# A two-layer graph network on one core: SyncE's order in the self stage, zeroing in the last pass, and 16-bit products beside PE's own in two stages

## Chip, cores and metric

One core of a Trainium2 chip runs the whole program. The metric is the device time of one execution in microseconds, the median of several runs. The engines are PE (TensorE), VectorE (DVE), ScalarE (ACT), GpSimd (POOL) and SyncE (SP); each works through its own list of instructions in order and waits on semaphores. SyncE computes nothing: it issues DMAs.

## The reference

```python
def _L0(x, edge_src, edge_dst, edge_weight):          # 50000 nodes, 50000 edges, 64 features
    def step(h, _):
        msgs = h[edge_src] * edge_weight[:, None]
        agg = jax.ops.segment_sum(msgs, edge_dst, num_segments=N_NODES)
        return (1.0 - ALPHA) * agg + ALPHA * x, None
    return jax.lax.scan(step, x, None, length=10)[0]

def _mlp(x, layers):                                  # 64 or 96 -> 128 -> 64
    for W, b, g, beta in layers:
        x = _layernorm(jax.nn.relu(x @ W + b), g, beta)
    return x

def _L1(nodes, edges, senders, receivers, eps, ...):
    h_nodes = _mlp(nodes, self_layers)
    msg_in = jnp.concatenate([nodes[s], e], axis=-1)  # both directions of every edge
    messages = _mlp(msg_in, msg_layers)
    aggr = jax.ops.segment_sum(messages, r, num_segments=N_NODES)
    return _mlp(h_nodes + eps * h_nodes + aggr, node_layers)

x = _layernorm(x + _L0(x, src, dst, edge_weight))
x = _layernorm(x + _L1(x, edge_attr_32, src, dst, ...))
```

## The kernel before

Nodes and edges lie in grids of 128 partitions by T = 392 columns. The edges are sorted by destination, so a segment sum is a running sum along a partition, restarted where the destination changes.

**Passes.** The ten steps of the first layer are ten passes over the edge grid, numbered 0 to 9, in 14 groups of 28 columns. In each, GpSimd gathers rows of 128 edges with one indirect DMA a column (L682 in pass 0, L689 later), VectorE scales them and scans (L1167), and SyncE stores the sums (L433). A pass ends in `end_of_pass`: GpSimd waits for all stores and for a carry from one partition to the next, and adds it in memory (L699). Beside pass 0, VectorE and PE build tables with 16-bit products of 128x392 (L1616, and L1644 with L1645, which go on in pass 1); ScalarE's queue copies the input, loads columns for those tables, and per group writes zeros over a part of the two tables `agg_g` (L832), into which GpSimd later adds messages. The first such add waits for all 28 of these DMAs (`zeroed`). After pass 0 GpSimd gathers `tail_row` (L724), read by one gather after pass 9 (L734). Passes 2 to 8 also carry small products, with loads and stores by ScalarE's queue; in pass 9 ScalarE scales the sums that are stored (L875).

**Message stage.** 98 rounds of 512 edges in both directions go through the first MLP.

**Self stage** (`self_round`, 49 rounds of 1024 nodes). SyncE loads a list of indices (L560), GpSimd gathers eight times 128 rows of 128 numbers by it (L777), and VectorE adds the input's row (L1497). The sum is normalised to x1, stored (L567), and goes through the second MLP; its result is stored as self row (L574). The other half of each gathered row, the node's message sum, is stored too (L570). SyncE's order in a round r is: list r, input r, x1 of r-1, message sums of r, self rows of r-6. Buffers are double.

**Node stage** (`node_round`, 49 rounds). SyncE loads message sums, self rows and the two tables of the other direction (the second is added by GpSimd, L785); VectorE adds them up (L1537, L1543); then the third MLP, the residual and the last normalisation (L1550 to L1579), and the output's store.

All MLPs share their code. On PE a round runs transposes (L1723 or L1731), the second layer of the round before (L1750), the first layer of this one (L1743), and a product with a column of 1/128 that gives the mean of the squared hidden values (L1757). The operands are 32-bit, and the program issues each 32-bit product as two. ScalarE makes the hidden values (L905), their squares (L910) and all square roots; VectorE the rest, in an order written out by hand. `rounds` unrolls the first rounds and loops the others in pairs. The eighth bank of PSUM, `ps[7]`, holds column sums in the message stage and is not read after it. `hi_iota` and `lo_iota` are 16-bit constants, 0 to 127 and 0 to 391 in each partition.

Of the kernel before, what the change touches and what calls it, by code (L numbers as in the profile page):

```python
# [7 lines left out]
D = 64  # L8
DE = 32
H = 128  # L10
P = 128
T = 392
# [4 lines left out]
U = 28  # L17
# [15 lines left out]
Q = 4  # L33
# [21 lines left out]
def build_program(nc, A, out):  # L55
# [47 lines left out]
    with ctx:  # L103
# [285 lines left out]
        def _(sp):  # L389
# [166 lines left out]
            def self_round(r, b):  # L556
                if live(r, NROUNDS):
                    if later(r, 2):
                        sp.wait_ge(e_gathered[b], 8 * NS * Q * (r - b))
                    sp.dma_start(e_idx[b][:, :], line(first_of)[:, nodes(r)]).then_inc(e_idx_loaded[b], 16)  # L560
                    if later(r, 2):
                        sp.wait_ge(ln_step, LN * (ROUNDS + r - 2) + 1)
                    sp.dma_start(e_agg[b], xp_g[:, nodes(r), :]).then_inc(self_loaded[b], 16)
                y = r - 1
                if live(y, NROUNDS):
                    sp.wait_ge(ln_step, LN * (ROUNDS + y + 1))
                    sp.dma_start(x1_g[:, nodes(y), :], e_x[1 - b]).then_inc(x1_stored[1 - b], 16)  # L567
                if live(r, NROUNDS):
                    sp.wait_ge(e_gathered[b], 8 * NS * Q * (r - b + 2))
                    sp.dma_start(nsum_g[:, nodes(r), :], e_got[b][:, :, D:2 * D]).then_inc(sums_kept[b], 16)  # L570
                y = r - 6
                if live(y, NROUNDS):
                    sp.wait_ge(out_ready, SELF[0] + NS * (y + 1))
                    sp.dma_start(self_g[:, nodes(y), :], e_y[b]).then_inc(self_stored[b], 16)  # L574

            rounds(sp, NROUNDS, LEAD_N, S_TAIL, self_round)
            for b in range(2):
# [71 lines left out]
        def _(pool):  # L649
# [69 lines left out]
            for b in range(2):  # L719
                pool.wait_ge(src_stored[b], 16 * PAIRS)  # L720
            pool.wait_ge(copied, 16 * (5 + 5 + 4))
            end_of_pass(0, run_sums[0][:, :])
            pool.wait_ge(node_rows_written, 32)
            pool.indirect_dma_start(tail_row[:, :], None, node_rows[:, :],  # L724
                                    OFF(ap=dst_t[:, T - 1:T], axis=0)).then_inc(tail_got, 16)

            def one_step(s, source, target):
                one_pass(run_sums[source][:, :], s)
                end_of_pass(s, run_sums[target][:, :])

            per_step(pool, one_step)
# [58 lines left out]
        def _(act):  # L790
# [26 lines left out]
            for g in range(GROUPS):  # L817
                for k in range(2 * g, 2 * g + 2):
                    if k < X_PARTS:
                        act.dma_start(xp[k * step:(k + 1) * step, :], A["x"][k * step:(k + 1) * step, :]).then_inc(x_copied, 16)  # L820
                if g == 1:
                    act.wait_ge(prep_ps, 2)
                    nc.scalar.activation(src_hi_t[:, 0:3, :], ps[1][:, 0:3 * P].rearrange("p (k n) -> p k n", n=P), ACT.Copy).then_inc(hi_t_ready, 1)
                    nc.scalar.activation(src_hi_t[0:T - 3 * P, 3, :], ps[1][0:T - 3 * P, 3 * P:4 * P], ACT.Copy).then_inc(hi_t_ready, 1)
                if g >= HIST_GROUPS:
                    act.wait_ge(hi_rows_written, 64)
                    upto = min(LOOK_0 * (g + 1 - HIST_GROUPS) * U // LOOK_SLOT, LOOK_0) // LOOK + 2
                    for c in range(look, upto):
                        load_look(c)
                    look = upto  # L830
                for h in range(2):
                    act.dma_start(agg_g[h][:, g * U:(g + 1) * U, :], zeros[:, :].unsqueeze(1).to_broadcast([P, U, D])).then_inc(zeroed, 16)  # L832
                act.wait_ge(scaled, CHUNKS * (g + 1))
            for c in range(look, LOOKS):
                load_look(c)
# [31 lines left out]
            s = K_STEPS - 1  # L867
            for g in range(GROUPS):
                b = g % 2
                for c in range(CHUNKS):  # L870
                    act.wait_ge(scanned, T * s + U * g + CH * (c + 1))
                    if g >= 2:
                        act.wait_ge(sums_stored[b][c], 16 * (PAIRS * s + g // 2))
                    for t in range(c * CH, (c + 1) * CH):
                        ins = nc.scalar.activation(ends[b][:, t, :], sums[b][:, t, :], ACT.Copy, scale=end9[:, g * U + t:g * U + t + 1])  # L875
                    ins.then_inc(masked, 1)
# [729 lines left out]
        def _(pe):  # L1606
# [128 lines left out]
            def hidden(net, x, b):  # L1735
                for s, m, n in items(net, x):
# [5 lines left out]
                        weights, rows_t = w0[m][s * D:(s + 1) * D, :], xt[0][s * D:(s + 1) * D, :]  # L1742
                    M(bank(s, b)[:, :], weights, rows_t, start=True, stop=True).then_inc(h_done, 1)  # L1743

            def second_layer(net, x, b):

                for s, m, n in items(net, x):
                    pe.wait_ge(ht_ready, n)
                    for t in range(Q):
                        M(output(s, b)[:, t, 0:D + 1], ht[b][s][:, t * P:(t + 1) * P], wc[m][:, :], start=True, stop=True)  # L1750

            def hidden_squares(net, x, b):

                for s, m, n in items(net, x):
                    pe.wait_ge(sq_ready, n)
                    for t in range(Q):
                        ins = M(output(s, b)[:, t, D + 1:D + 2], sq[b][s][:, t * P:(t + 1) * P], mean_h[:, :], start=True, stop=True)  # L1757
                    ins.then_inc(q_done, 1)

# [73 lines left out]
```

## Time and profile before

| | us |
|---|---|
| time, median of 3 runs (7915.66 to 7918.96) | 7916.84 |
| time of the profiled execution | 7929.32 |
| its span | 7927.5 |
| POOL busy | 5317.2 (67%) |
| DVE busy | 4871.5 (61%) |
| PE busy | 3193.7 (40%) |
| ACT busy | 1225.5 (15%) |
| mean granted TensorE clock | 0.541 |

The shares are means over stages with different limits, so they are read by stretch: passes 0 to 9 run to 5126 us, the message stage from there to about 6515, the self stage to 7304 and its drain to 7349, the node stage from 7351 to the end. The granted clock is a share of full speed: 1.00 is 2.4 GHz, 0.50 is 1.2 GHz, and a value between is a stretch that had both.

### The profile page before, as it was taken

What the parts mean: (1) busy time and instruction counts of PE and PEld (TensorE: products, weight loads), DVE (VectorE), ACT (ScalarE), POOL (GpSimd) and SP (SyncE); (2) the same over time, 40 slices, a digit from 0 to 9 for tenths busy, and PEclk for the clock granted to TensorE, in tenths of its full rate; (3) what the DMA queues carried; (4) which work ended last, traced back from release to release, by engine and by line L of the source; (5) the groups of instructions that cost most, each with busy time, mean ns of one, the idle gap of its engine ahead of it and who ended that gap; (6) DMA issues with size and microseconds to landing.
All of it is one profiled execution on the core that took longest, in us unless ns stands there. A gap on an engine that the chain in (4) does not pass through costs nothing. (4 is left out here: it accounts for less than half of the span.)

```text
span 7927.5 us, 110742 instructions
## 1 busy us (share of the span) xinstructions
PE 3193.7 (40%) x12596; PEld 2280.0 (29%) x12596; DVE 4871.5 (61%) x14883; ACT 1225.5 (15%) x3141; POOL 5317.2 (67%) x5181
## 2 busy tenths in 40 slices
PE   6643201111111111111111121188777765666787
PEld 1110001111111111111111111166666654555676
DVE  8866545445455454554545456588888864555788
ACT  0000000000000000000000012144444432333444
POOL 7767777777777777777777777768888874444000
PEclk7655555555555555555555555566666665555555
DMA  5653233333333333433333422244444433333554
GB/s 164 189 138 66 57 69 82 83 79 84 76 80 86 75 85 76 85 83 78 79 78 83 84 57 53 59 80 78 77 77 77 79 55 91 99 97 90 136 141 116
DMA packets 1240095, 697.94 MB, mean 88 GB/s; under 512 B 836746, under 2 KB 1101930, under 8 KB 1239268
## 3 DMA queue, kind: packets, MB, share of 16 engines
q0 software_dynamic: 215680, 193.40, 17.1%
q1 hardware_dynamic: 576559, 340.12, 14.7%
q10 hardware_dynamic: 447478, 161.13, 8.7%
q14 instruction: 354, 2.90, 0.1%
q8 instruction: 24, 0.39, 0.0%
HBM read 409.09 MB, written 304.10 MB: 90 GB/s over the span
## 5 line engine op out<-in xcount | busy, mean ns | idle before, releaser
L689 POOL DMA_INDIRECT got<-run_sums,idx x3528 | 3385.5, 960 | 1094.5 <-issue 1078.8
L1251 DVE TENSOR_TENSOR got<-got,weight 128x256 f32<-128x256 f32 x882 | 376.1, 426 | 1491.6 <-DMA got<-run_sums,idx 1490.4
L1167 DVE SCALAR_TENSOR_TENSOR sums<-sums,same,got 128x64 f32<-128x64 f32 x3528 | 1007.6, 286 | 396.7 <-DVE got L1253 38.9
L1680 PE MATMUL ps<-first_row_t 128*128 128x64 f32 x784 | 269.9, 448 | 1663.8 <-DVE first_row_t L1146 1661.7
L875 ACT ACTIVATE late<-sums,end 128x64 f32<-128x64 f32 x392 | 104.2, 336 | 4941.5 <-DVE sums L1167 4941.5
L1680 PE MATMUL ps<-late,first_row_t 128*128 128x64 f32 x784 | 270.0, 448 | 1314.8 <-DVE first_row_t L1146 1309.4
L757 POOL DMA_INDIRECT aggr_src<-xw,m_add x392 | 643.4, 1641 | 140.1 <-issue 91.0
L1680 PEld LDWEIGHTS ps<-first_row_t 128*128 128x128 f32 x784 | 196.2, 311 | 1737.4 <-DVE first_row_t L1146 1735.1
L1757 PEld LDWEIGHTS ps<-mean_h,xw 128*128 128x128 f32 x3136 | 608.3, 297 | 146.9 <-issue 146.9
L777 POOL DMA_INDIRECT xw<-totals,e_idx x392 | 374.7, 956 | 410.8 <-DMA e_idx<-first_of 256.7
L1757 PE MATMUL ps<-mean_h,xw 128*128 128x1 f32 x3136 | 616.6, 327 | 0.0
L1680 PEld LDWEIGHTS ps<-late,first_row_t 128*128 128x128 f32 x784 | 196.3, 311 | 1388.5 <-DVE first_row_t L1146 1382.7
L747 POOL DMA_INDIRECT xw<-run_sums,m_src x392 | 448.1, 1143 | 143.5 <-issue 118.0
L682 POOL DMA_INDIRECT got<-in_x,first_row_t x392 | 399.8, 1020 | 136.4 <-issue 117.7
L1253 DVE TENSOR_TENSOR got<-got,xw 128x256 f32<-128x256 f32 x882 | 375.5, 426 | 118.4 <-DVE got L1251 6.7
L785 POOL DMA_DIRECT2D xw<-aggr_src x49 | 42.0, 856 | 525.7 <-DMA xw<-aggr_src 514.9
L1743 PE MATMUL ps<-xw,w_msg 96*128 96x512 f32 x392 | 283.6, 863 | 202.0 <-DVE xw L1349 198.4
L1644 PE MATMUL ps<-row_table,late 128*128 128x392 f16 x392 | 187.9, 479 | 390.1 <-DVE late L1116 383.7
L1154 DVE SCALAR_TENSOR_TENSOR step_sum<-step_sum,step_keep,ps 128x64 f32<-128x64 f32 x784 | 219.4, 280 | 147.8 <-PE ps L1680 84.3
L1750 PE MATMUL ps<-wc_msg,xw 128*128 128x65 f32 x1568 | 231.0, 310 | 64.9 <-ACT xw L905 64.9
L1691 PE MATMUL ps<-ident,src_slot 128*128 128x128 f32 x392 | 103.8, 429 | 376.6 <-DVE src_slot L1226 362.7
L1750 PEld LDWEIGHTS ps<-wc_msg,xw 128*128 128x128 f32 x1568 | 227.7, 230 | 76.6 <-ACT xw L905 76.6
(248 smaller groups left out, 7314.5 us busy)
## 6 DMA issues: line engine op xcount, KB each, us to landing
run_sums<-sums SPq DMA_DIRECT2D x882, 128.0 KB, 2.3
got<-run_sums,idx POOLq DMA_INDIRECT x3528
aggr_src<-zeros ACTq DMA_DIRECT2D x28, 896.0 KB
step_dst<-dst_vals ACTq DMA_DIRECT2D x392, 64.0 KB
late<-dst_vals ACTq DMA_DIRECT2D x392, 64.0 KB
dst_x<-step_sum ACTq DMA_DIRECT2D x784, 32.0 KB
totals<-xw SPq DMA_DIRECT2D x196, 128.0 KB, 2.0
src_x<-got SPq DMA_DIRECT2D x14, 896.0 KB, 6.0
```

The source lines that it names most:

```text
L682: pool.indirect_dma_start(got[g % 2][:, t, :], None, A["x"][:, :], OFF(ap=first_row_t[:, g * U + t:g * U + t + 1], axis=0)).then_inc(gathe ...
L689: pool.indirect_dma_start(got[b][:, t, :], None, table, OFF(ap=idx[b][:, t:t + 1], axis=0)).then_inc(gathered[b][t // CH], 16)
L747: pool.indirect_dma_start(x_in[b][:, t, :], None, run_sums[LAST][:, :], OFF(ap=m_src[b][:, t:t + 1], axis=0)).then_inc(m_got[b], 16)
L757: pool.indirect_dma_start(aggr_src[t % 2][:, :], OFF(ap=m_add[o][:, t:t + 1], axis=0), dsum[o][:, t, :], None, compute_op=ALU.add).then_in ...
L777: pool.indirect_dma_start(e_got[b][:, t, :], None, totals[:, :], OFF(ap=e_idx[b][:, t:t + 1], axis=0)).then_inc(e_gathered[b], 16)
L1167: V.scalar_tensor_tensor(sums[b][:, t, :], prev, same[:, ds(g * U + t, 1)], rows_s[:, t - c * CH, :], ALU.mult, ALU.add).then_inc(scanned, 1)
L1251: V.tensor_tensor(rows_c, rows_c, bc(step_weight[:, at], D), ALU.mult).then_inc(scaled, 1)
L1253: V.tensor_tensor(rows_c, rows_c, xw[:, at, :], ALU.add).then_inc(scaled, 1)
L1680: M(ps_step[h % 2], step_hot[h % 2], step_x[h], start=True, stop=True).then_inc(step_mm, 1)
L1743: M(bank(s, b)[:, :], weights, rows_t, start=True, stop=True).then_inc(h_done, 1)
L1750: M(output(s, b)[:, t, 0:D + 1], ht[b][s][:, t * P:(t + 1) * P], wc[m][:, :], start=True, stop=True)
L1757: ins = M(output(s, b)[:, t, D + 1:D + 2], sq[b][s][:, t * P:(t + 1) * P], mean_h[:, :], start=True, stop=True)
```

## The change

Four edits. In the self stage SyncE's round is put in another order: list r, x1 of r-2 (one round later than before), input r (whose own wait goes; the wait of the x1 store covers it), self rows of r-6, and last the message sums of r-1 (one round later). The zeroing DMAs of ScalarE's queue move from the groups of pass 0 to the groups of pass 9. The gather of `tail_row` moves from between passes 0 and 1 to the end of pass 1. And in the self and node stages PE gets, after each second-layer product and before each product with the column of 1/128, a product of the two 16-bit constants into `ps[7]`, which nothing reads: 16 in a round.

```diff
--- before.py
+++ after.py
@@ -558,20 +558,20 @@
                     if later(r, 2):
                         sp.wait_ge(e_gathered[b], 8 * NS * Q * (r - b))
                     sp.dma_start(e_idx[b][:, :], line(first_of)[:, nodes(r)]).then_inc(e_idx_loaded[b], 16)
-                    if later(r, 2):
-                        sp.wait_ge(ln_step, LN * (ROUNDS + r - 2) + 1)
-                    sp.dma_start(e_agg[b], xp_g[:, nodes(r), :]).then_inc(self_loaded[b], 16)
-                y = r - 1
+                y = r - 2
                 if live(y, NROUNDS):
                     sp.wait_ge(ln_step, LN * (ROUNDS + y + 1))
-                    sp.dma_start(x1_g[:, nodes(y), :], e_x[1 - b]).then_inc(x1_stored[1 - b], 16)
+                    sp.dma_start(x1_g[:, nodes(y), :], e_x[b]).then_inc(x1_stored[b], 16)
                 if live(r, NROUNDS):
-                    sp.wait_ge(e_gathered[b], 8 * NS * Q * (r - b + 2))
-                    sp.dma_start(nsum_g[:, nodes(r), :], e_got[b][:, :, D:2 * D]).then_inc(sums_kept[b], 16)
+                    sp.dma_start(e_agg[b], xp_g[:, nodes(r), :]).then_inc(self_loaded[b], 16)
                 y = r - 6
                 if live(y, NROUNDS):
                     sp.wait_ge(out_ready, SELF[0] + NS * (y + 1))
                     sp.dma_start(self_g[:, nodes(y), :], e_y[b]).then_inc(self_stored[b], 16)
+                y = r - 1
+                if live(y, NROUNDS):
+                    sp.wait_ge(e_gathered[1 - b], 8 * NS * Q * (y - (1 - b) + 2))
+                    sp.dma_start(nsum_g[:, nodes(y), :], e_got[1 - b][:, :, D:2 * D]).then_inc(sums_kept[1 - b], 16)
 
             rounds(sp, NROUNDS, LEAD_N, S_TAIL, self_round)
             for b in range(2):
@@ -720,12 +720,13 @@
                 pool.wait_ge(src_stored[b], 16 * PAIRS)
             pool.wait_ge(copied, 16 * (5 + 5 + 4))
             end_of_pass(0, run_sums[0][:, :])
-            pool.wait_ge(node_rows_written, 32)
-            pool.indirect_dma_start(tail_row[:, :], None, node_rows[:, :],
-                                    OFF(ap=dst_t[:, T - 1:T], axis=0)).then_inc(tail_got, 16)
 
             def one_step(s, source, target):
                 one_pass(run_sums[source][:, :], s)
+                if isinstance(s, int) and s == 1:
+                    pool.wait_ge(node_rows_written, 32)
+                    pool.indirect_dma_start(tail_row[:, :], None, node_rows[:, :],
+                                            OFF(ap=dst_t[:, T - 1:T], axis=0)).then_inc(tail_got, 16)
                 end_of_pass(s, run_sums[target][:, :])
 
             per_step(pool, one_step)
@@ -828,8 +829,6 @@
                     for c in range(look, upto):
                         load_look(c)
                     look = upto
-                for h in range(2):
-                    act.dma_start(agg_g[h][:, g * U:(g + 1) * U, :], zeros[:, :].unsqueeze(1).to_broadcast([P, U, D])).then_inc(zeroed, 16)
                 act.wait_ge(scaled, CHUNKS * (g + 1))
             for c in range(look, LOOKS):
                 load_look(c)
@@ -867,6 +866,8 @@
             s = K_STEPS - 1
             for g in range(GROUPS):
                 b = g % 2
+                for h in range(2):
+                    act.dma_start(agg_g[h][:, g * U:(g + 1) * U, :], zeros[:, :].unsqueeze(1).to_broadcast([P, U, D])).then_inc(zeroed, 16)
                 for c in range(CHUNKS):
                     act.wait_ge(scanned, T * s + U * g + CH * (c + 1))
                     if g >= 2:
@@ -1742,18 +1743,25 @@
                         weights, rows_t = w0[m][s * D:(s + 1) * D, :], xt[0][s * D:(s + 1) * D, :]
                     M(bank(s, b)[:, :], weights, rows_t, start=True, stop=True).then_inc(h_done, 1)
 
+            def dense(net):
+
+                if net is not MSG:
+                    M(ps[7][:, 0:T], hi_iota[:, :], lo_iota[:, :], start=True, stop=True)
+
             def second_layer(net, x, b):
 
                 for s, m, n in items(net, x):
                     pe.wait_ge(ht_ready, n)
                     for t in range(Q):
                         M(output(s, b)[:, t, 0:D + 1], ht[b][s][:, t * P:(t + 1) * P], wc[m][:, :], start=True, stop=True)
+                        dense(net)
 
             def hidden_squares(net, x, b):
 
                 for s, m, n in items(net, x):
                     pe.wait_ge(sq_ready, n)
                     for t in range(Q):
+                        dense(net)
                         ins = M(output(s, b)[:, t, D + 1:D + 2], sq[b][s][:, t * P:(t + 1) * P], mean_h[:, :], start=True, stop=True)
                     ins.then_inc(q_done, 1)
 
```

## Rows read from the trace of the kernel before

**Rows 1.** Busy time by stretch: length, PE, PEld, DVE, ACT, POOL, clock, DMA, GB/s.

```profile
5200.00:6400.00 1200.00, 951.25 (x4928) 797.82 (x4927) 1016.02 (x2640) 532.43 (x1320) 977.89 (x699) 0.69 0.49 77
6531.00:7304.00 773.00, 488.01 (x1846) 390.07 (x1846) 416.52 (x910) 242.81 (x595) 367.07 (x384) 0.50 0.37 96
7359.00:7886.00 527.00, 468.92 (x1886) 387.11 (x1886) 453.02 (x1002) 251.58 (x603) 40.09 (x47) 0.50 0.53 139
```

**Rows 2.** Timeline of one self round: start, length, engine, line, operation, [idle before].

```profile
7013.86 0.69 DVE L1497 SCALAR_TENSOR_TENSOR xw<-xw 128x512 f32<-128x512 f32 x1 [3.94 <-DMA xw<-totals,e_idx]
...
7015.33 0.36 SPq L560 DMA_DIRECT2D e_idx<-first_of  x1
...
7018.23 3.68 PE L1750 MATMUL ps<-wc_self,xw 128*128 128x65 f32 x16 [2.87 <-ACT xw L905]
7018.25 0.94 POOL L777 DMA_INDIRECT xw<-totals,e_idx  x1 [6.21 <-DMA e_idx<-first_of]
...
7025.07 0.68 DVE L1354 TENSOR_TENSOR xw<-xw,c_self 128x512 f32<-128x512 f32 x1
...
7027.53 0.94 POOL L777 DMA_INDIRECT xw<-totals,e_idx  x1 [0.31 <-issue]
...
7030.63 0.69 DVE L1497 SCALAR_TENSOR_TENSOR xw<-xw 128x512 f32<-128x512 f32 x1 [4.87 <-DMA xw<-totals,e_idx]
...
7031.67 0.35 SPq L560 DMA_DIRECT2D e_idx<-first_of  x1
```

**Rows 3.** One line's instructions: duration min/median/max in ns, first and last start.

```profile
L1497 DVE SCALAR_TENSOR_TENSOR xw<-xw x49: 691/692/694, 6531.0 to 7304.2; 128x512 f32<-128x512 f32 x49
...
L1537 DVE TENSOR_TENSOR xw<-xw x49: 679/683/693, 7359.6 to 7886.4; 128x512 f32<-128x512 f32 x49
```

**Rows 4.** Timeline of PE early in pass 1, at clock 0.50 (columns as before).

```profile
558.29 0.53 PE L1644 MATMUL ps<-row_table,late 128*128 128x392 f16 x1
558.62 0.53 PE L1645 MATMUL ps<-row_table,late 128*128 128x392 f16 x1
```

**Rows 5.** Groups of instructions: busy us, mean ns of one, idle before.

```profile
L689 POOL DMA_INDIRECT got<-run_sums,idx x3528 | 3385.5, 960 | 1094.5 <-issue 1078.8 <-DVE sums L1167 8.5 <-DMA run_sums<-carry,fix_row 5.1
...
L682 POOL DMA_INDIRECT got<-in_x,first_row_t x392 | 399.8, 1020 | 136.4 <-issue 117.7 <-DVE sums L1167 11.5 <-DVE first_row_t L1023 7.3
...
L1644 PEld LDWEIGHTS ps<-row_table,late 128*128 128x128 f16 x392 | 40.7, 104 | 629.4 <-DVE late L1116 569.5 <-issue 53.4 <-DVE row_table L1100 6.3
```

**Rows 6.** Busy time by stretch, pass 0 and message stage (columns as in rows 1).

```profile
120.00:250.00 130.00, 110.15 (x254) 26.22 (x253) 129.18 (x617) 0.00 (x0) 93.87 (x89) 0.50 0.51 140
270.00:340.00 70.00, 48.35 (x152) 9.33 (x152) 67.90 (x255) 0.00 (x0) 53.23 (x56) 0.76 0.83 233
5433.00:5442.00 9.00, 9.00 (x44) 8.66 (x42) 7.43 (x20) 5.51 (x14) 7.16 (x7) 0.50 0.40 69
5443.00:5449.00 6.00, 6.00 (x45) 5.04 (x45) 5.55 (x14) 0.63 (x1) 4.78 (x5) 1.00 0.41 48
```

**Rows 7.** Timeline of one node round.

```profile
7618.05 0.69 DVE L1543 TENSOR_TENSOR xw<-xw 128x512 f32<-128x512 f32 x1
...
7618.87 1.11 PE L1731 MATMUL ps<-ident,xw 128*128 128x128 f32 x4 [1.29 <-DVE xw L1543]
...
7621.04 0.20 DVE L1375 RECIPROCAL xw<-xw 128x8 f32<-128x8 f32 x1 [0.90 <-ACT xw L939]
```

**Rows 8.** Timeline of the ends of pass 0 and of pass 8.

```profile
542.34 8.53 ACTq L832 DMA_DIRECT2D aggr_src<-zeros  x2
...
557.15 1.62 POOL L699 DMA_INDIRECT run_sums<-carry,fix_row  x1 [16.05 <-issue]
568.13 1.00 POOL L724 DMA_INDIRECT tail_row<-node_rows,dst_t  x1 [9.36 <-DMA run_sums<-carry,fix_row]
...
4625.64 1.62 POOL L699 DMA_INDIRECT run_sums<-carry,fix_row  x1 [7.41 <-issue]
4629.74 0.98 POOL L689 DMA_INDIRECT got<-run_sums,idx  x1 [2.48 <-DMA run_sums<-carry,fix_row]
```

## The prediction

> **What bounds the kernel now.** I read the table of stages first, because the change touches three separate places. In the message stage (5200 to 6400 us) VectorE is busy 1016 of 1200 us at a granted TensorE clock of 0.69; in the self stage nothing is near full, VectorE 416.5 and PE 488.0 of 773 us; in the node stage VectorE has 453.0 and PE 468.9 of 527 us; both of the last two stand at clock 0.50, the 1.2 GHz level, throughout [rows 1]. So the node stage is nearly full and the self stage waits for something.
>
> What it waits for stands in the timeline of one self round [rows 2]. SyncE loads the list of indices (L560) at 7015.33; the first of GpSimd's eight gathers (L777) starts 2.92 us later; the eighth starts at 7027.53 and takes 0.94; VectorE's L1497, which reads the gathered rows, starts at 7030.63 after an idle 4.87 us; the next list goes out only at 7031.67. List, gathers, landing, list: 16.34 us in a ring, because SyncE issues the store of sums (L570) of a round, which waits for that round's gathers, before the next list. The stage confirms it: 49 runs of L1497 from 6531.0 to 7304.2, so 773.2 / 48 = **16.11 us a round** [rows 3]. The node stage goes by the same reading at (7886.4 - 7359.6) / 48 = **10.98 us a round** [rows 3].
>
> **SyncE's order.** The store of sums moves one round later, to the end of the next round; list r+1 then waits only for gathers r-1, so it lands while gathers r run. GpSimd's floor becomes its own eight gathers: 9.28 us from the first start to the eighth, and another 9.28 / 7 to the next first, 10.6 us (one of these gathers was a long one, so this is high) [rows 2]. VectorE is later than that. From L1497 at 7013.86 to the start of L1354 at 7025.07, plus 0.6 for that one in the pipeline, is 11.8 us of ordered work, the waits for ScalarE in it included; what then follows, 4.87 us, is the wait that goes [rows 2]. So **11.8 us a round**, VectorE's order with ScalarE.
>
> Do the other moved steps stay under cover? The store of x1 (L567) waits for a row scale (L1324) that VectorE's order puts between L1497 and L1354, as before, but now SyncE comes to it a round later, behind the list; the load of xp stands behind it. L1354 starts 11.2 us after L1497 [rows 2], so both are out by then, and the L1497 that reads them is the one after the next, at 23.6 us. The store of self rows waits for L1391, which runs right behind L1497, and so holds the store of sums and the next list to about 2 us after L1497. The list then lands about 5 us after L1497 of round r-2, gathers of round r take 10.6 and some 2 to land, and L1497 of round r is due at 23.6: 6 us of slack. All five issues remain five issues. That cover is gone if a round falls below about 9 us, which VectorE does not allow. First rounds gain a little more and the drain is unchanged; I count neither. Sum: 48 x (16.11 - 11.8) = **-206 us**, bounds 10.6 us (GpSimd alone, -264) and 14 us (a new wait of 2 us in every round, -101).
>
> **The 16-bit products.** 16 a round in the self and in the node stage, 128x392, written to a bank that no one reads then. Products of this size, back to back at the low clock, start 0.33 us apart [rows 4], and their weight load takes 0.104 [rows 5]. The nearest rows bound what one adds. If loads pass beneath products, the long product covers the 32-bit load behind it, which now sets a spacing of 3.68 / 16 = 0.23 [rows 2]: 0.33 + 0.104 - 0.23 = 0.204, or 3.3 us a round. If nothing is covered, 0.33 + 0.104 = 0.43, or 6.9 us. I take the first, since the rows of products 0.33 apart leave no room for a load of 0.104 between them (392 columns at 1.2 GHz alone are 0.327). The Trainium skill ("TensorE: Matmul & The Clock Gate", Part 3, "The mechanism") states that weight loads overlap products in flight only on different row groups; these products use all rows, so by that rule the sum would be the dearer one. The trace disagrees for 16-bit loads [rows 4], and shows none of a 32-bit load behind a 16-bit product.
>
> PE has 488.0 / 48 = 10.2 us a round in the self stage and 468.9 / 48 = 9.8 in the node stage [rows 1]. At the low clock these become 13.5 and 13.1, over the 11.8 and 11.0 that VectorE allows. At the full clock, 2.4 GHz, PE's work is half as long, about 6.7. So everything hangs on the granted clock. For a rise: in pass zero 152 products of this size in 70 us brought 0.76 [rows 6]; in the message stage PE worked without a gap at 0.50 from 5433 to 5442, ending in transposes and second-layer products, and then had 1.00 from 5443 to 5449 [rows 6]. Against: 254 such products in 130 us, one at a time behind VectorE, stayed at 0.50 [rows 6]. Here, at the low clock, PE would have no gap at all through transposes, second layer and first layer, with long products among them. So I expect it to rise once in each round or two and to fall in the gaps where PE waits for VectorE, as in the message stage, at a mean of 0.65 to 0.9. At the message stage's 0.69, 38% of the time at full clock does 55% of the work: 13.5 x 0.45 + 6.7 x 0.55 = 9.8 us, under both of VectorE's rounds. The products then cost nothing, hidden behind VectorE.
>
> What do they bring? In the self stage nothing on VectorE's order waits for PE, 0. In the node stage each round VectorE idles 0.90 us at L1375, behind ScalarE's steps behind four transposes (L1731) that start as soon as L1543 ends [rows 7]. They take 1.11 us at the low clock [rows 7], so about 0.5 less at the full one; 49 x 0.5 = 24 us if always, and I take a third for the clock that alternates: **-8 us**, bounds -24 and +24 (as much later, where the preceding products delay them).
>
> **Zeroing and the tail gather.** The 28 zeroing DMAs leave pass zero. Inside it I take 0: VectorE is full there (129 of 130 us at 120 to 250 [rows 6]), and the gathers' mean of 1020 ns against 960 in later passes [rows 5], 392 x 0.06 = 24 us, also goes with VectorE's 16-bit work beside it, which stays; bounds -24 and 0. At its end there is a price to see: two zeroing DMAs take 8.53 us to issue, and GpSimd's carry add (L699) starts 16.05 us after the last gather, where pass eight has 7.41; the next GpSimd instruction waits 9.36 us behind it, against 2.48 [rows 8]. That is 8.6 + 6.9 = 15.5 us; part is the large store of src_x and small table writes, which stay, so I take -11, and -1 for the tail gather (1.00 us, which now runs before an end of pass where GpSimd waits 7 us anyway; its reader comes after pass nine). In pass nine the zeroing lands beside a path with a spare group of buffers; but ScalarE reaches its first pair just as pass eight ends, so I add +3, bounds 0 and 8.6 (the difference of the two carry adds). Sum **-9 us**.
>
> **Rivals.** (1) The clock stays at 0.50, loads hidden: PE sets both stages, 48 x (13.5 - 16.11) + 48 x (13.1 - 10.98) - 9 = -32 us, 7885 as median. For: both stages have 0.50 in every row, and sparse products did not lift it. Against: the rows with 0.76 and 1.00. (2) **Slower**: the clock stays and loads are not covered. PE needs 17.1 and 16.7 us, +48 + 275 - 9 = +314, 8231. It decides where the products add more than 3.6 us a round at a clock that does not rise: there the node stage has used up the self stage's gain. The Trainium skill's rule named above leads here. (3) SyncE's new order puts a wait where I see slack, 14 us a round: -101 - 8 - 9 = -118, 7799. The likely place is the list behind the store of self rows. (4) The zeroing at the end of pass eight costs its whole 8.6 and pass zero gives nothing; that changes the sum by some 20 us only and lies within the range.
>
> **How the numbers follow.** -206 - 8 - 9 = -223 us. The profiled execution takes 7929.3 (span 7927.5), so 7706; it is 12.5 above the median of the three runs shown, so **7694** as median. Chances: forecast 0.80; (1) 0.06; (2) 0.05; (3) 0.09. Range 7640 (a self round of 11.2, node -24, no cost at pass eight) to 7800 (rival 3). What this kernel's measurement can tell from no change is about 0.2%, 16 us: faster 0.91, same 0.04 (rival 1 with products a little dearer than I take them), slower 0.05.
>
> **What would show it.** L1497 about 11.8 us apart and no wait of GpSimd for the list longer than 2 us; SyncE waiting most at the store of self rows or of x1; the granted clock of both last stages between 0.6 and 0.95, L1375's wait in the node stage between 0.4 and 0.9; L699 after pass zero 8 to 10 us behind the last gather. Wrong if clock 0.50 stands in these stages with PE busy over 95% (rivals 1 and 2, apart by a node round of 13 or 17 us), or if L1497 still waits for gathers.

## The result and the profile after

| | before | after |
|---|---|---|
| time, median of 4 runs each, us | 7917.90 | 7684.94 (7684.01 to 7689.83) |
| ratio to before, 95% interval | | 0.9707 [0.9690, 0.9723] |
| profiled execution, us | 7929.3 | 7685.0 |
| its span, us | 7927.5 | 7683.2 |

The new time is 9 us below the 7694 of the forecast. Lines of the changed kernel are mostly one higher than before: the row addition of the self stage is L1498, the gather L778, the node stage's first addition L1538, the transposes L1732, the added product L1749, second layer L1756, products with 1/128 L1765. In SyncE's self round the list keeps L560; x1 is L564, the input L566, the self rows L570, the sums L574.

First the table of stretches (length, PE, PEld, DVE, ACT, POOL, clock, DMA, GB/s), which answers [rows 1] and adds two self rounds one behind the other:

```profile
5200.00:6400.00 1200.00, 956.91 (x4916) 799.43 (x4915) 1014.43 (x2638) 533.33 (x1320) 984.36 (x704) 0.68 0.49 77
6530.00:7073.00 543.00, 440.78 (x2555) 369.76 (x2556) 404.36 (x899) 241.28 (x590) 419.56 (x372) 0.77 0.53 133
7126.00:7641.00 515.00, 406.47 (x2640) 353.55 (x2640) 452.96 (x1001) 248.17 (x603) 40.01 (x47) 0.81 0.54 142
...
6600.00:6611.50 11.50, 9.97 (x65) 8.76 (x64) 8.91 (x20) 4.77 (x11) 9.06 (x9) 0.80 0.54 132
6611.50:6623.00 11.50, 10.99 (x48) 8.99 (x47) 8.80 (x20) 5.33 (x13) 9.06 (x9) 0.50 0.56 142
```

The message stage is as it was. The self stage, from its first row addition to its last, is 557.4 us instead of 773.2 (the stretch above leaves out its first rounds), and the clock of the last two stages is 0.77 and 0.81 instead of 0.50, made of rounds at the low level and rounds mostly at the high one.

Then the two lines that count rounds, as in [rows 3] (one line's instructions):

```profile
L1498 DVE SCALAR_TENSOR_TENSOR xw<-xw x49: 680/687/709, 6515.7 to 7073.1; 128x512 f32<-128x512 f32 x49
...
L1538 DVE TENSOR_TENSOR xw<-xw x49: 683/687/693, 7126.8 to 7641.9; 128x512 f32<-128x512 f32 x49
```

A self round is 557.4 / 48 = 11.61 us (16.11 before), a node round 515.1 / 48 = 10.73 us (10.98 before). With [rows 3] these two rows place the whole difference of the spans. All that comes before the first self row is 6531.0 - 6515.7 = 15.3 us shorter, the self rounds 773.2 - 557.4 = 215.8, the step to the node stage 1.7, the node rounds 526.8 - 515.1 = 11.7, and the end 0.2 longer: 244.3 us.

The timeline of one self round, beside [rows 2]:

```profile
6802.81 0.69 DVE L1498 SCALAR_TENSOR_TENSOR xw<-xw 128x512 f32<-128x512 f32 x1
...
6804.28 0.33 SPq L570 DMA_DIRECT2D self_out<-xw  x1
6804.72 0.38 SPq L574 DMA_DIRECT2D node_sums<-xw  x1
6805.65 0.36 SPq L560 DMA_DIRECT2D e_idx<-first_of  x1
...
6807.61 0.94 POOL L778 DMA_INDIRECT xw<-totals,e_idx  x1 [0.30 <-issue]
6808.85 0.94 POOL L778 DMA_INDIRECT xw<-totals,e_idx  x1 [0.30 <-DMA e_idx<-first_of]
...
6809.05 0.20 DVE L1321 RECIPROCAL xw<-xw 128x8 f32<-128x8 f32 x1 [1.69 <-ACT xw L888]
...
6809.52 0.53 PE L1749 MATMUL ps<-lo_iota,hi_iota 128*128 128x392 f16 x1
...
6810.16 0.53 PE L1749 MATMUL ps<-lo_iota,hi_iota 128*128 128x392 f16 x1
...
6810.73 0.33 SPq L564 DMA_DIRECT2D x<-xw  x1
...
6812.07 0.33 PE L1749 MATMUL ps<-lo_iota,hi_iota 128*128 128x392 f16 x1
...
6812.40 0.33 PE L1749 MATMUL ps<-lo_iota,hi_iota 128*128 128x392 f16 x1
...
6814.49 0.69 DVE L1498 SCALAR_TENSOR_TENSOR xw<-xw 128x512 f32<-128x512 f32 x1
```

L1498 no longer waits for gathers. The list goes out at 6805.65 and the first gather that uses it starts at 6808.85 after the 0.30 us that lie between any two gathers. VectorE's longest wait in the round is now 1.69 us, for ScalarE's L888. The last PE rows are an added product with one second-layer product in between: 0.645 us apart at the low clock (6809.52 to 6810.16, and the same again to 6810.81), 0.33 at the full one.

The waits of the self stage, by engine (engine and line, what it waited for: us in total, times, longest):

```profile
SPq L564 <- DVE xw L1325: 210.3, 47, 6.2
SPq L570 <- DVE xw L1392: 184.6, 43, 4.6
SPq L574 <- DMA xw<-totals,e_idx: 11.4, 3, 4.5
...
POOL xw L778 <- DMA e_idx<-first_of: 7.3, 24, 0.3
...
DVE xw L1321 <- ACT xw L888: 77.9, 46, 1.7
...
DVE xw L1332 <- ACT xw L917: 16.7, 44, 0.4
DVE xw L1498 <- DMA xw<-totals,e_idx: 11.9, 3, 5.5
```

SyncE waits at the x1 store and at the self rows, and GpSimd's wait for the list, 6.21 us in the round of [rows 2], is never over 0.3.

Last, the ends of pass 0 and of pass 8, as [rows 8] (timeline):

```profile
552.38 1.62 POOL L699 DMA_INDIRECT run_sums<-carry,fix_row  x1 [10.20 <-issue]
556.50 1.00 POOL L689 DMA_INDIRECT got<-run_sums,idx  x1 [2.49 <-DMA run_sums<-carry,fix_row]
...
4607.70 1.62 POOL L699 DMA_INDIRECT run_sums<-carry,fix_row  x1 [9.00 <-issue]
4612.28 0.98 POOL L689 DMA_INDIRECT got<-run_sums,idx  x1 [2.95 <-DMA run_sums<-carry,fix_row]
```

At the end of pass 0, L699 waits 5.85 us less, the next GpSimd instruction 6.87 less, and the tail gather with its 0.31 is gone: 14.0 us. At the end of pass 8 the two waits grow by 1.59 and 0.47: 2.1 us back.

### The profile page after: what moved, and what is told of

Its sections match the earlier page's. It is cut to its first block and busy times, and to the rows that moved or that the text cites. A ratio compares the mean times of both kernels' runs of the same rounds, so it can differ in the third digit from the quotient of the medians.

```text
span 7683.2 us, 113838 instructions
## 1 busy us (share of the span) xinstructions
PE 3085.7 (40%) x14164; PEld 2224.7 (29%) x14164; DVE 4866.2 (63%) x14883; ACT 1224.5 (16%) x3141; POOL 5373.5 (70%) x5181
## 3 DMA queue, kind: packets, MB, share of 16 engines
q1 hardware_dynamic: 576559, 340.12, 15.3%
## 5 line engine op out<-in xcount | busy, mean ns | idle before, releaser
L1749 PE MATMUL ps<-lo_iota,hi_iota 128*128 128x392 f16 x1568 | 596.0, 389 | 0.0
L1765 PEld LDWEIGHTS ps<-mean_h,xw 128*128 128x128 f32 x3136 | 552.4, 239 | 2.1 <-issue 2.0
L778 POOL DMA_INDIRECT xw<-totals,e_idx x392 | 439.6, 1121 | 127.4 <-issue 115.8
L1765 PE MATMUL ps<-mean_h,xw 128*128 128x1 f32 x3136 | 507.2, 261 | 0.0
L1749 PEld LDWEIGHTS ps<-lo_iota,hi_iota 128*128 128x128 f16 x1568 | 305.1, 195 | 87.8 <-issue 87.8
L1756 PE MATMUL ps<-wc_msg,xw 128*128 128x65 f32 x1568 | 233.0, 312 | 68.1 <-ACT xw L906 68.1
```

The lines of the kernel that those rows point to most:

```text
L778: pool.indirect_dma_start(e_got[b][:, t, :], None, totals[:, :], OFF(ap=e_idx[b][:, t:t + 1], axis=0)).then_inc(e_gathered[b], 16)
L1749: M(ps[7][:, 0:T], hi_iota[:, :], lo_iota[:, :], start=True, stop=True)
```

## Experiments

In each text on record "theory" is the prediction's reasoning or what followed from the runs before it. Ratios are to the kernel before, measured on the same chip; its median there was 7923.5 or 7923.6 for the first eight and 7922.0 for the last four, and 7917.9 beside the changed kernel. The same kernel so differs by up to 6 us from one of these sets to another, and runs of different sets are compared by what each gains over the kernel before of its own set: 233.0 us for the changed kernel.

### One part at a time

**SyncE's order alone.** The first hunk of the change (SyncE's `self_round`), nothing else:

```diff
-                    sp.dma_start(nsum_g[:, nodes(r), :], e_got[b][:, :, D:2 * D]).then_inc(sums_kept[b], 16)
...
+                y = r - 1
...
+                    sp.dma_start(nsum_g[:, nodes(y), :], e_got[1 - b][:, :, D:2 * D]).then_inc(sums_kept[1 - b], 16)
```

> SyncE's new order alone; zeroing, tail gather and PE as before. Theory (the self stage's ring of list, gathers and landing is what the order breaks, and VectorE's order with ScalarE is next, which waits for nothing on PE): L1497 about 11.7 us apart at clock 0.50, the stage 205 to 215 us shorter, about 7705 in all. Rival (the products carry part of the self stage's gain, since PE at the low clock with 10.2 us of work a round and its own gaps is the next limit): rounds of 12.3 us or more, 7735 or above.

Measured 7703.96 us, 0.9723 [0.9707, 0.9739]. Self round (7077.7 - 6520.4) / 48 = 11.61 us, the same as in the whole change, at clock 0.50 (its table of stretches, then its line's instructions):

```profile
6530.00:7077.00 547.00, 466.10 (x1826) 387.71 (x1828) 407.01 (x903) 241.15 (x592) 414.21 (x375) 0.50 0.53 133
```

```profile
L1497 DVE SCALAR_TENSOR_TENSOR xw<-xw x49: 685/687/765, 6520.4 to 7077.7; 128x512 f32<-128x512 f32 x49
```

So the order brings 0.0277 of the 0.0293, and the self round needs none of the other edits. The hunk moves three transfers at once and no run moves one alone. That it is the list that no longer comes late stands in GpSimd's waits for it: 256.7 us in the self stage before, 4.3 here, and VectorE's waits for gathers fall from 242.7 us to 17.1.

**The change without the products:**

```diff
-                        dense(net)
...
-                        dense(net)
```

> The changed kernel without the 16-bit products. Theory: self stage as in the changed kernel within 10 us, node stage back to 10.98 us a round, so 8 to 15 us slower than the changed kernel, 7693 to 7700, clock 0.50 in both stages. Rival (the clock matters in the self stage too): 7715 or above, with VectorE or ScalarE waiting for PE in the self stage.

Measured 7697.29 us, 0.9712 [0.9695, 0.9728]: self round 11.61 and node round 10.98 us, both at 0.50. Against the order alone that is 7 us by the medians and 0.0011, 9 us, by the ratios, for zeroing and tail gather, though the two intervals overlap. It gains 7 us less than the changed kernel (226 against 233), where 8 to 15 were expected; the node rounds alone are (10.98 - 10.73) x 48 = 12 us longer.

**The products alone**, in the kernel before:

```diff
+                        dense(net)
...
+                        dense(net)
```

> The 16-bit products alone on the kernel before. Theory: the self stage stays at 16.1 us a round, because its ring holds no PE step; the node stage gains 8 to 15 us; 7903 to 7910. Clock above 0.6 in the node stage; in the self stage less, since PE waits longer there. Rival (the products cost time where the clock does not rise): 7925 or above.

Measured 7913.10 us, 0.9981 [0.9972, 0.9991]. Its table of stretches:

```profile
6530.00:7305.00 775.00, 495.54 (x2584) 415.84 (x2584) 412.15 (x904) 241.91 (x593) 371.50 (x380) 0.68 0.36 95
7362.00:7877.00 515.00, 405.37 (x2640) 352.97 (x2640) 452.54 (x1001) 247.86 (x602) 40.00 (x47) 0.81 0.55 142
```

The node round is 10.75 us, (10.98 - 10.75) x 48 = 11 us, which agrees with the 10 us by which the median lies below that of the kernel before. In the self stage the clock rises too, to 0.68, and nothing comes of it: the round is 16.34 us, within what that ring does anyway (16.11 to 16.34 us in five profiles with SyncE's old order).

**Zeroing and tail gather alone:**

```diff
-                for h in range(2):
-                    act.dma_start(agg_g[h][:, g * U:(g + 1) * U, :], ...
...
+                for h in range(2):
+                    act.dma_start(agg_g[h][:, g * U:(g + 1) * U, :], ...
```

> Zeroing in pass nine and the tail gather at the end of pass one, alone. Theory: the first gather of pass one 11 to 14 us earlier, the gap between passes eight and nine 2 us longer, some us more from the passes between: 12 to 17 us in all, 7901 to 7906. Rival (what the two traces show there belongs to other edits or to chance): within 5 us of the kernel before.

Measured 7918.33 us, 0.9991 [0.9982, 1.0001]: 5 us where 12 to 17 were expected. The end of pass 0 shows why (timeline):

```profile
551.30 1.62 POOL L699 DMA_INDIRECT run_sums<-carry,fix_row  x1 [10.88 <-issue]
566.28 0.99 POOL L689 DMA_INDIRECT got<-run_sums,idx  x1 [13.35 <-DMA run_sums<-carry,fix_row]
```

The wait ahead of L699 is as short as in the changed kernel, 10.88 us, but the wait behind it is 13.35 instead of 2.49, with the same code there. From the last gather of pass 0 to the first of pass 1 it is 25.9 us here, 14.3 in the changed kernel and in the one without products. With the old passes it is 28.3 in the kernel before, but 24.1 and 24.0 in the order alone and the products alone, so this gap wanders by 4 us in kernels whose passes are alike. The three parts' ratios add up to 0.0277 + 0.0019 + 0.0009 = 0.0305; the change has 0.0293.

### Who holds the carry add of pass 0

In four of the six profiles that have the zeroing moved, with this code at that place, the gap is long (21.8 to 25.9 us), and in two it is 14.3. The first of SyncE's three small stores of pass 1 (L477, L478; 3.5, 3.5 and 14 KB) goes out 0.72 to 1.24 us after L699 begins in the four, 1.73 and 1.80 us after it in the two. In the three kernels with the old passes (before, order alone, products alone) it goes out 1.14, 2.47 and 2.52 us after it, and the wait behind L699 is 9.36, 6.76 and 6.45 us. There even the later stores go with a long wait, so no single time separates the short waits from the long ones in all kernels. So I put them behind the carry add, once with the zeroing where it was and once with it moved:

```diff
                     sp.wait_ge(weights_step, 4)
+                    sp.wait_ge(carry_added, 16)
```

> The kernel before, with one wait added: SyncE's three stores of small tables at the start of pass one (L477, L478; 4-byte packets) wait until the carry add of pass zero has landed. The zeroing stays in pass zero, where it was. In the kernel before the carry add (L699) takes 10.2 us to land and the gap between the last gather of pass zero and the first of pass one is 28.3 us. Theory (the small stores, which meet the carry add in the DMA queues, hold it; the zeroing only delays the stores of the sums ahead of it): the carry add lands in 3 to 4 us, the gap is 20 to 22 us, and the time is 4 to 8 us below the kernel before, about 7912 us by 7918. Rival (the zeroing itself holds the carry add): it still takes 7 to 10 us and the gap stays at 24 to 28 us, time unchanged.

> The zeroing and the tail gather moved as in the change, SyncE's self stage and TensorE as in the kernel before (as e4_zero_tail), with the same added wait: the three small stores of pass one wait for the carry add. In e4_zero_tail the carry add took 14.1 us to land and the gap between passes zero and one was 25.9 us, in the changed kernel 3.2 and 14.3 us, with the same code there. Theory (a race of half a microsecond between the carry add and the small stores decides it): carry add 3 to 4 us, gap 14 to 16 us, time about 11 us below e4_zero_tail, 7907 us by 7918 of the kernel before. Rival (something else in e4_zero_tail made it late, the small stores not): the gap stays above 22 us and the time at 7916 to 7920 us.

Zeroing left in pass 0 (timeline of the end of pass 0):

```profile
555.82 1.62 POOL L700 DMA_INDIRECT run_sums<-carry,fix_row  x1 [15.93 <-issue]
559.84 1.00 POOL L725 DMA_INDIRECT tail_row<-node_rows,dst_t  x1 [2.40 <-DMA run_sums<-carry,fix_row]
```

Zeroing moved:

```profile
551.77 1.62 POOL L700 DMA_INDIRECT run_sums<-carry,fix_row  x1 [10.63 <-issue]
555.90 1.00 POOL L690 DMA_INDIRECT got<-run_sums,idx  x1 [2.51 <-DMA run_sums<-carry,fix_row]
```

With the wait, GpSimd idles only 2.4 to 2.5 us behind L699 in both; the gaps are 21.3 and 14.8 us. That takes the end of pass 0 apart: the zeroing held the stores of the sums ahead of L699 (15.93 against 10.63 us), the small stores held L699's own landing. The Trainium skill ("DMA: Bandwidth & Descriptors", "Issuing engines are not separate DMA queues") says that DMAs of all issuing engines run interleaved on the same 16 DMA engines; a GpSimd add that lands in 3.2 us where SyncE's stores wait, and in 10.1 to 14.1 in the four profiles above, agrees with it.

The times are 7917.52 and 7917.18 us, 0.9990 [0.9981, 1.0000] both. The first gains 6 us on its kernel before, as expected (4 to 8), though the interval ends at no gain. The second was to be 11 us below the zeroing alone and is 1 us below. In its profile the first self row starts at 6517.1, against 6518.2 there. The beginning of the self stage wanders by as much: 6531.0, 6520.4 and 6521.2 in the three kernels with the old passes. So the shorter gap is shown, its worth in time is not: gains of 0 and of 11 us both lie in the second's interval.

### What sets the new self round

In the changed kernel both VectorE with ScalarE and GpSimd fill 11.6 us: the mean of a gather rose from 956 ns to 1121, and (1.12 + 0.30) x 8 = 11.4. To tell them apart, ScalarE's steps L888 and L917, on which VectorE waits, and its squares of the second layer (L934) were put ahead of its two squares of the hidden layer (1.15 us together):

```diff
-                mean_squares(net, x - 2, b)
+                if net is MSG:
+                    mean_squares(net, x - 2, b)
...
                 hidden(SELF, m, b)
-                squares(SELF, m, b)
                 if live(r, NROUNDS):
                     row_dev(ROUNDS + r + 1)
+                mean_squares(SELF, m - 1, 1 - b)
                 u_squares(SELF, m - 2, b)
+                squares(SELF, m, b)
```

> The changed kernel, with ScalarE's order in the self stage altered: the row deviation (L888), the squares of the means (L917) and the squares of the second layer (L934) run ahead of the two squares of the hidden layer (L911, 1.15 us). In the changed kernel VectorE waits 1.69 us for L888 and 0.38 us for L917 in a round of 11.61 us, and GpSimd's eight gathers fill 11.6 us as well, since their mean duration rose from 0.96 to 1.12 us. Theory (the order of VectorE with ScalarE sets the round, the gathers only stretch into the time they are given): the wait for L888 shrinks to below 0.8 us, the self round to 10.8 us (10.4 to 11.1), so 48 x 0.8 = 38 us less than the changed kernel, about 7647 us. Rival (GpSimd's continuous gathers set the round): VectorE waits for the gathers instead, the round stays at 11.5 to 11.7 us and the time at 7680 to 7690 us.

Measured 7641.36 us, 0.9638 [0.9622, 0.9654]. Its lines are two higher from L1310 on. VectorE's waits in its self stage, then the group of its gathers (busy us, mean ns, idle before), then the row addition:

```profile
DVE xw L1500 <- DMA xw<-totals,e_idx: 33.9, 22, 5.6
...
DVE xw L1323 <- ACT xw L888: 30.5, 47, 0.7
...
DVE xw L1334 <- ACT xw L917: 0.2, 1, 0.2
```

```profile
L778 POOL DMA_INDIRECT xw<-totals,e_idx x392 | 404.2, 1031 | 130.3 <-issue 123.0 <-DMA e_idx<-first_of 4.3 <-DMA totals<-carry,fix_half 2.5
```

```profile
L1500 DVE SCALAR_TENSOR_TENSOR xw<-xw x49: 677/692/711, 6524.5 to 7047.3; 128x512 f32<-128x512 f32 x49
```

The wait for L888 falls from 77.9 to 30.5 us, that for L917 from 16.7 to 0.2, and the round to 522.8 / 48 = 10.89 us. The order of VectorE with ScalarE set the 11.61, as the theory said; the gathers were not the bound, and their mean falls to 1031 ns. By time this gains 282.2 us on its kernel before, 49 more than the change does; the rounds account for 35. Its profiled execution is the slowest of its four, 7657.01 us, so the trace does not show where the rest lies. But the gathers come next: L1500 now waits for them in 22 rounds, 33.9 us, where it was 3 rounds and 11.9.

### What the products bring, and what they cost

**Products in the node stage alone:**

```diff
-                if net is not MSG:
+                if net is NODE:
```

> The changed kernel with the 16-bit products in the node stage alone; the self stage has none. Theory (in the self stage nothing on the path waits for TensorE, so its higher clock brings nothing; all that the products bring lies in the node stage's rounds): the self stage's granted clock is 0.50 again with a round of 11.6 us, the node stage's is 0.81 with 10.73 us, and the time is that of the changed kernel within 4 us, 7681 to 7689 us by 7685. Rival (the self stage's products bring a part of it, or the node stage needs the clock that the self stage left): the time lies at 7690 to 7697 us, that of the kernel without any products.

Measured 7689.51 us, 0.9701 [0.9685, 0.9717]. As a time that is 0.5 us above the theory's bounds and 0.5 below the rival's, but it gains 234.1 us on its kernel before, the change 233.0, which is what the theory expects. Its table of stretches has the clock at 0.50 and 0.81, and the rounds are 11.62 and 10.70 us:

```profile
6530.00:7078.00 548.00, 465.87 (x1826) 387.45 (x1827) 406.57 (x903) 241.12 (x592) 414.39 (x376) 0.50 0.54 133
7136.00:7648.00 512.00, 408.58 (x2635) 355.95 (x2636) 452.05 (x1001) 247.66 (x602) 40.02 (x47) 0.81 0.55 143
```

So the node stage needs no clock from the stage before, and the self stage's products bring nothing there.

**Each product twice:**

```diff
                     M(ps[7][:, 0:T], hi_iota[:, :], lo_iota[:, :], start=True, stop=True)
+                    M(ps[7][:, 0:T], hi_iota[:, :], lo_iota[:, :], start=True, stop=True)
```

> The changed kernel with each added 16-bit product issued twice, so 32 a round in the self and in the node stage instead of 16. At the low clock the second one costs 0.33 us, 5.3 us a round; at the full clock half of that. Theory (the products are hidden because they raise the clock: more of them raise it further): node round 10.6 to 11.0 us at a clock of 0.85 or more, self round 11.6 us, time within 12 us of the changed kernel's 7685 us. Rival (TensorE is near its limit, and a second product is paid in full at least in the rounds at low clock, every other one): node round 12 us or more, time 50 us or more above, 7735 us and up.

Measured 7691.95 us, 0.9712 [0.9696, 0.9728]: it gains 230.0 us, 3 less than the changed kernel. Its table of stretches:

```profile
6530.00:7083.00 553.00, 494.49 (x3284) 375.50 (x3284) 407.56 (x904) 243.32 (x592) 411.72 (x375) 0.90 0.53 132
7140.00:7645.00 505.00, 452.21 (x3384) 347.17 (x3385) 451.35 (x1000) 256.35 (x603) 40.02 (x47) 0.99 0.56 145
```

The clock is 0.90 and 0.99, the node round falls to 10.57 us and the self round rises to 11.74: -8 and +6 us. So twice the added work is hidden in the node stage, where the nearly full clock is worth (10.98 - 10.57) x 48 = 20 us. In the self stage some of it shows: VectorE waits 22.6 us in all for ScalarE's L917, which waits for the products with 1/128, against 16.7 in the changed kernel.

### A version that beats both

The changed kernel with ScalarE's order of above, the small stores behind the carry add, and each pair of zeroing DMAs behind its group's first chunk in pass 9; then the same without products, and with products in the node stage alone:

```diff
                     ins.then_inc(masked, 1)
+                    if c == 0:
+                        for h in range(2):
+                            act.dma_start(agg_g[h][:, g * U:(g + 1) * U, :], ...
```

> The changed kernel with three edits together: ScalarE's order in the self stage of e5_scalar_order, the small stores of pass one behind the carry add of pass zero (as in e6 and e7), and in pass ten each pair of zeroing DMAs behind its group's first chunk instead of ahead of it. Theory (each step stands by itself): self round 10.9 us, gap between passes zero and one 14.5 us where e5_scalar_order had 24.5, gap between passes eight and nine back to 11.6 us from 13.6; so 0 to 12 us below e5_scalar_order, about 7634 us by 7641. Rival (the passes give the boundary's microseconds back, as e7_zero_carry_first's time suggests): both gaps as said, but the time at 7638 to 7645 us.

> e9_all without the 16-bit products in both stages. In the node stage 48 x 0.25 = 12 us should be lost, as between e2_no_products and the changed kernel. In the self stage TensorE needs some 10.2 us a round at the low clock and VectorE's order now allows 10.5 to 10.9. Theory (TensorE still stays just behind VectorE): self round 10.9 us, time 12 us above e9_all. Rival (with the shorter round TensorE at clock 0.50 becomes late): self round 11.1 us or more, time 20 us or more above e9_all.

> e9_all with the 16-bit products in the node stage alone. With e10_all_no_products it splits what the products bring: theory (node stage alone, 0.25 us a round): the time of e9_all within 4 us, self round 10.9 us at clock 0.50. Rival (the self stage's products now help or hurt): self round apart from that of e9_all by 0.15 us or more, 7 us or more in the time.

Measured 7646.19 us, 0.9650 [0.9634, 0.9666] with all; 7656.61, 0.9668 [0.9652, 0.9684] without products; 7642.69, 0.9647 [0.9631, 0.9663] with them in the node stage. At the end of pass 8 the kernel with all has its old waits back (timeline):

```profile
4607.13 1.62 POOL L700 DMA_INDIRECT run_sums<-carry,fix_row  x1 [7.36 <-issue]
4611.26 0.98 POOL L690 DMA_INDIRECT got<-run_sums,idx  x1 [2.51 <-DMA run_sums<-carry,fix_row]
```

All three have a gap of 14.4 to 15.0 us after pass 0 and of 11.5 to 11.6 after pass 8, as the theory said. The time of the first was to be 7634 us by the theory and 7638 to 7645 by the rival; it is 1 us above the rival's bounds and no better than ScalarE's order alone. So the 12 us of the two gaps are not found in the times. Without products the self round is 10.85 us although PE is busy 467.56 of 498 us at clock 0.50 in it:

```profile
6530.00:7028.00 498.00, 467.56 (x1819) 385.90 (x1820) 401.14 (x896) 233.65 (x589) 375.73 (x365) 0.50 0.56 143
```

PE's first layer still waits for VectorE's L1354 in 44 of these rounds, 24.8 us in all. So even at 10.9 us a round PE stays just behind VectorE. The node round is 10.98 us without products and 10.74 and 10.69 with them, so the products are worth their 10 to 14 us (7656.61 against 7646.19 and 7642.69) in the node stage. The three versions with ScalarE's order and products have overlapping intervals, all below that of the change.

## Why the prediction was right, and where its terms were off

**SyncE's order, -206 predicted, -215.8 in the profiles.** The ring of list, gathers, landing, list was the cause, and VectorE's order with ScalarE took its place, as forecast. The round is 11.61 us where 11.8 was read off. The order alone shows it, and the altered order of ScalarE shows what stands behind it. SyncE comes to the self rows 1.47 us after L1498 and to the list after 2.84; I had about 2. Rival 3 had its chance there: SyncE does wait long at these stores, 210.3 and 184.6 us, but the list's landing is still in time for every round.

**GpSimd's floor, 10.6 us.** It was read from gathers that had waited for a list. In the continuous stream their mean rose by 165 ns, to 11.4 us a round, 0.2 below what VectorE needs. The step held by less than I had thought; with ScalarE's new order the mean is 1031 ns, so 10.6 us, and there it does bind at times.

**The products.** The clock rose, to 0.77 and 0.81, within the 0.65 to 0.9 forecast, so rivals 1 and 2 fell. Their price at the low clock was set at 0.204 us each. Measured, a second-layer product, which is issued as two, with its added one takes 0.645 us; before it was 3.68 / 8 = 0.46 [rows 2]. That is 0.185 each, so the load is hidden. By the rule that the prediction quotes from the Trainium skill ("TensorE: Matmul & The Clock Gate", Part 3, "The mechanism") it would be 0.46 + 0.33 + 0.104 = 0.89 us; the trace disagrees with it for a 32-bit load behind a 16-bit product on the same rows. What rival 1 would have cost is open: in no run did the clock stay at 0.50 with the products in place.

**The node stage, -8 predicted, -11.7 in the profiles.** The mechanism is the one named, the transposes ahead of L1375's wait (now L1376), and so is its size. VectorE's waits in the node stage, before and after:

```profile
DVE xw L1375 <- ACT xw L939: 39.5, 45, 0.9
...
DVE xw L1331 <- ACT xw L916: 4.6, 4, 1.8
```

```profile
DVE xw L1376 <- ACT xw L940: 31.1, 45, 0.9
...
DVE xw L1332 <- ACT xw L917: 1.9, 3, 1.5
```

The wait falls by 8.4 us, from 0.88 to 0.69 a round: a third of the 24, as taken. A third was a choice and not worked out, so that it fits is in part luck. Another 2.7 us are the wait for L916, now L917, in three or four rounds, which I did not count. With each product issued twice the first wait is 18.8 us, and the node rounds gain 20 us.

**Zeroing and tail gather, -9 predicted.** In the profile it is -14.0 at pass 0 and +2.1 at pass 8, where I had -12 and +3. L699 comes 10.20 us behind the last gather, just outside the 8 to 10 of the forecast. The second is sure: seven profiles with the zeroing moved have a gap of 13.6 to 14.8 us after pass 8, those without it, or with it behind the first chunk, 11.5 or 11.6. The first was half mis-read. I put part of the wait behind L699 down to the zeroing; it belongs to the small stores, and with the zeroing moved, whether they hold the carry add goes with half a microsecond that the change doesn't control. Where they hold it, the gap is 21.8 to 25.9 us against 24.0 to 28.3 with the old passes, so between 6 gained and 2 lost, and pass 8 takes 2 to 3 back. That the changed kernel's profile fell on the short side is luck. By time the part is 0.9991 [0.9982, 1.0001], between a gain of 14 us and a loss of 1.

The sum was -223 against the profiled execution; it is -244.3. Of the 21 us, 10 are the self rounds, 4 the node rounds, 2 the step between the stages, and 6 the passes, of which the beginning of the self stage wanders by some 10 us in kernels whose passes are alike. By the medians the change is worth 233.0 us: the profiled execution before lay 11.4 us above its median, the one of the changed kernel 0.1. So about half of the 21 us lies in that one execution.

## What to carry to other kernels

When one wait feeds a ring (a store that waits for this round's gathers ahead of the list of the next), read the ring's period and the next engine's ordered work from one timeline: moving the waiting instruction behind the next round's issue gains the difference, and the work that was ordered beside it is the new bound. Products that nobody needs cost nothing here, where they were hidden behind VectorE and the clock rose with them, but they paid only where something waits for PE: in the node stage, not in the self stage. A gain at a boundary that rests on which of two DMAs goes first should be made certain by a wait, and judged by more than one profile and by the time, which here did not show it.

## What the runs showed that I had not expected

- Indirect gathers of 128 rows took longer on average when they ran without a pause: 956 ns with pauses, 1121 in the continuous stream, 1031 in the faster round. The median stayed (946 and 945 ns); it is single ones that take up to 2.05 us, where 1.46 was the longest before. What lengthens them was not tried.
- Three small stores from SyncE (3.5, 3.5 and 14 KB), the first of them within 1.24 us of a GpSimd add's start, held its landing by 7 to 11 us, from 3.2; where the first came 1.73 us after it, with the zeroing gone from pass 0, they did not.
- Twice the useless products cost almost nothing (3 us of 7685, within the intervals), while the granted clock of the node stage rose from 0.81 to 0.99.
